# Row gathers of two segment sums: how many blocks ahead of the summing engine they may be issued

## The edit

The two numbers of blocks that a gather may be ahead of the last read block become the sizes of the two rings. The rings, the groups of four, the wait for the landing of the group two before, and all the consumers stay.

```diff
 GROUP, FLIGHT, BEFORE = 4, 4, 2
 TOLD_T = HALF_STEP
-LEAD_A, LEAD_T, TURNS = 16, 16, 8
+RING_A, RING_T = 44, 32
+LEAD_A, LEAD_T, TURNS = RING_A, RING_T, 8
 assert LEAD_A % GROUP == 0 and LEAD_T % GROUP == 0 and P % GROUP == 0
-RING_A, RING_T = 44, 32
```

## The computation

```python
# layer 1: neighbour sums
h = layernorm(x) @ weight + bias
agg = segment_sum(h[src], dst, 3125)
x = x + agg / maximum(degree, 1)
# layer 3: relation sums, 32 relations made of 8 bases
w = einsum('rb,bio->rio', w_comp, bases)
msg = einsum('ni,rio->nro', layernorm(x), w)[src, edge_type_32] * edge_weight1
x = x + relu(segment_sum(msg, dst, 3125))
```

## Baseline

| what | value |
|---|---|
| median of three runs | 2305.2 us |
| the profiled execution | 2295.42 us, its span 2293.5 us |
| mean granted clock of TensorE | 0.85 |
| busy: PE, DVE, POOL, ACT | 74%, 55%, 48%, 31% |
| neighbour sums, first to last gather | 48.2 to 679.9 us |
| relation sums, first to last gather | 1310.7 to 2021.5 us |

### Its profile

How to read it: one execution, slowest core, us unless ns; L and a number is a source line. 1 busy time by engine, 2 the same in 40 slices (tenths; PEclk the granted TensorE clock), 3 DMA queues, 4 the chain that set the end, 5 groups by cost and what they waited for, 6 DMA issues and landing times. The chain is left out here.

```text
span 2293.5 us, 31147 instructions
## 1 busy us (share of the span) xinstructions
PE 1696.9 (74%) x8956; PEld 1342.7 (59%) x8956; DVE 1272.8 (55%) x3728; ACT 700.9 (31%) x1589; POOL 1097.5 (48%) x1127
## 2 busy tenths in 40 slices
PE   2777667677767799999915457777777777776997
PEld 1554345454545576777714446666667666664786
DVE  6777877777778311212147645555555555666235
ACT  1010246655552222222205622222222222223221
POOL 1656766666650666666650165555555555510000
PEclk9788578877799799999957878988888788877999
DMA  5223233333332122232260634444444444521001
GB/s 164 74 69 95 85 98 108 108 100 106 106 88 74 30 70 69 69 90 69 84 156 11 213 114 151 147 154 152 150 150 150 145 129 135 166 58 42 1 1 56
DMA packets 166718, 231.48 MB, mean 101 GB/s; under 512 B 36500, under 2 KB 124854, under 8 KB 163606
## 3 DMA queue, kind: packets, MB, share of 16 engines
q0 software_dynamic: 48592, 108.85, 17.1%
q1 hardware_dynamic: 113328, 115.73, 15.9%
q10 hardware_dynamic: 4630, 4.90, 0.6%
HBM read 176.80 MB, written 105.03 MB: 123 GB/s over the span
## 5 line engine op out<-in xcount | busy, mean ns | idle before, releaser
L484 POOL DMA_INDIRECT edge_rows<-xn_table,visit_source x416 | 399.1, 959 | 421.7 <-ACT held L2294 178.7
L484 POOL DMA_INDIRECT shared_space<-xn_table,edge_source x391 | 400.7, 1025 | 277.2 <-issue 105.2
L2308 PE MATMUL part<-coef,held 128*128 128x128 f32 x2368 | 385.7, 310 | 186.9 <-issue 97.9
L2308 PEld LDWEIGHTS part<-coef,held 128*128 128x128 f32 x2368 | 358.1, 221 | 226.1 <-issue 150.5
L2355 DVE SCALAR_TENSOR_TENSOR window_sums<-window_sums,fine_keep,part 128x256 f32 x592 | 282.4, 477 | 319.8 <-remote 270.9
L878 PE MATMUL part<-shared_space,hot 128*128 x832 | 296.2, 497 | 91.1 <-issue 49.3
L2294 ACT ACTIVATE held<-edge_rows 128x256 f32 x592 | 195.5, 403 | 525.6 <-remote 374.0
L1665 POOL DMA_INDIRECT gall<-attention_table,attention_source x256 | 245.5, 959 | 131.2 <-issue 68.1
L878 PEld LDWEIGHTS part<-shared_space,hot 128*128 128x128 f32 x832 | 180.1, 241 | 154.0 <-issue 130.8
L1326 DVE TENSOR_TENSOR shared_space<-shared_space,part 128x257 f32 x416 | 175.1, 421 | 144.6 <-PE part L878 47.4
L2326 PE MATMUL z_ps<-bases,z 128*128 128x256 f32 x704 | 210.7, 419 | 24.5 <-issue 23.8
(11 more groups left out here) (540 smaller groups left out, 1987.7 us busy)
## 6 DMA issues: line engine op xcount, KB each, us to landing
basis_sums<-window_sums SPq DMA_DIRECT2D x74, 1024.0 KB
z<-basis_sums SPq DMA_DIRECT2D x22, 1024.0 KB
expert_rows<-ys SPq DMA_DIRECT2D x20, 640.0 KB
shared_space<-expert_rows SPq DMA_DIRECT2D x25, 512.0 KB, 4.6
W<-in_L_ffn_W SPq DMA_DIRECT2D x20, 512.0 KB
gall<-attention_digits SPq DMA_DIRECT2D x32, 256.0 KB
edge_rows<-xn_table,visit_source POOLq DMA_INDIRECT x416
shared_space<-xn_table,edge_source POOLq DMA_INDIRECT x391
```

The source lines that it names most:

```text
L484: pool.indirect_dma_start(rows[:, b % ring, 0:D], None, table, bass.IndirectOffsetOnAxis(ap=sources[:, b:b + 1].bitcast(U32), axis=0)).the ...
L2308: mm = nc.tensor.matmul(part[n][:, c * P:(c + 1) * P], held[n][:, c * P:(c + 1) * P], coef[n][:, :, :].rearrange("p b w -> p (b w)"), star ...
```

## On the chip

Run time went up by 1.8%.

| what | before | after |
|---|---|---|
| median of ten runs each | 2304.13 us (2294.9 to 2311.63) | 2345.69 us (2340.76 to 2350.46) |
| ratio, with its 95% interval | | 1.0181 [1.0161, 1.0201] |
| the profiled execution, its span | 2295.42, 2293.5 us | 2343.85, 2341.9 us |
| mean granted clock of TensorE | 0.85 | 0.847 |
| neighbour sums, first to last add | 68.9 to 694.7 us: 625.8 | 69.3 to 729.7 us: 660.4 |

The kernel became 41.6 us slower. The "first to last add" counts from the first start of VectorE's add (L1326 or L2355) to the last. Of the 48.4 us between the two spans, the neighbour sums hold 34.6 us and the relation sums 8.7 us; some 5 us arise between them.

The account below looks back on a forecast made before the run. GpSimd's slack was taken as off the path, with TensorE held in the relation sums by VectorE's coefficients and its own slower clock. Seen starvation of 8.2 us plus an estimated 7 us gave 15 us, 2305 to 2290 us; range 2235 to 2314 us.

Parts of the forecast that it names:

- The change can only take away GpSimd's waits for the consumers: Both sums: only GpSimd's waits for the consumers can go, 178.7 us in the relation sums and 96.9 us in the neighbour sums.
- GpSimd has slack: Both sums: GpSimd's own work is about 537 of 711 us and 504 of 632 us, so its waits are nearly all off the path.
- Starvation that is seen: Consumers lacking rows: ScalarE 8.0 us in the relation sums, TensorE 0.2 us in the neighbour sums; 8.2 us goes.
- 7 us more for what the profile files elsewhere: Consumers' waits for rows that the profile files under "issue" or "remote": an estimated 7 us goes.
- The landing wait of two groups stays: GpSimd's gathers: this wait is unchanged, so no more gathers are in flight than before.
- The strongest other side: DMA queues: gathers meet window sums' stores and loads, VectorE waits 1 us for each of about 25 tiles, giving 2325 us.
- The rival: Unattributed waits are largely rows: up to half of GpSimd's waits come back, time near 2200 us; held for unlikely.
- TensorE's slower clock: Relation sums: it holds TensorE, beside VectorE's coefficients (50.8 us in 36 waits); the lead touches neither.

## Afterwards

### Why the prediction was wrong

The forecast was 2290 us within 2235 to 2314; the kernel took 2345.7 us, 41.6 more than before.

**The main cause.** The lead is the number of blocks that a gather may be ahead of the last block read. The longer lead allows, in each stage, one run of gathers that GpSimd issues back to back until the ring is full: 44 in the neighbour sums and 32 in the relation sums, one per 1.25 us, where it had been 16. Some way into such a run TensorE's own instructions come only now and then, and VectorE and ScalarE, which wait for TensorE's count of finished products, nearly stand still with it. Between 60 and 120 us the changed kernel made 9 adds of the neighbour sums, the old one 34. The 28 extra gathers of the first run take 28 x 1.25 = 35 us, and the neighbour sums became 34.6 us longer (that the two agree so closely may be chance, as will be seen); the 16 of the second take 20 us, and the adds there fell 22 us behind in the opening, of which 13 us came back at the end.

How a stop ends, from the changed kernel's relation sums (start, duration, engine, line; in brackets the idle time before it and its releaser):

```profile
1389.05 0.37 PE L2308 MATMUL part<-coef,held 128*128 128x128 f32 x1 [3.13 <-issue]
...
1391.15 0.37 PE L2308 MATMUL part<-coef,held 128*128 128x128 f32 x1 [1.73 <-issue]
...
1393.25 0.37 PE L2308 MATMUL part<-coef,held 128*128 128x128 f32 x1 [1.73 <-issue]
...
1397.00 0.48 DVE L2355 SCALAR_TENSOR_TENSOR window_sums<-window_sums,fine_keep,part 128x256 f32 x1 [23.33 <-remote]
...
1397.04 1.34 ACT L2294 ACTIVATE held<-edge_rows 128x256 f32 x4 [24.77 <-remote]
```

From 1375.75 to 1393.25 us TensorE's record has eight matmuls, 2.1 to 3.5 us apart, each of 0.37 us, and "issue" means that they waited for nothing that the profile shows. VectorE and ScalarE start 0.17 and 0.21 us after TensorE's matmul of 1396.83 us; the program has both wait at this point for TensorE's count (lines 2353 and 2293). So their "remote" waits are here waits for TensorE.

That the stop goes with a run, and not with the start of a stage, is what the experiments show. With GpSimd held to the old lead until the ring had been filled once, the stop came later, over the gathers that then ran in one piece from 112 to 164 us (5 adds from 120 to 160 us, 18 before), and the kernel still lost 1.67%. With a pause at least every eight gathers and the full lead no gap between two adds was over 9.0 us, and the loss was 0.64%. Against the old lead with the same pauses it was 0.82%, so about 1.0 of the 1.8 points went with the pauses. For the relation sums that split is rough, since with the pauses ScalarE waited 204.3 us for the message that rows had landed, where it was 8.0 us before, and the lead hardly bound any more. The rest, 19 us of the neighbour sums without any long stop, is not settled, so that the run of 44 need not be the whole of the 34.6 us.

A long run is not enough by itself. The changed kernel between 280 and 300 us (PE, PEld, DVE, ACT and POOL with the number of instructions, clock, DMA share, GB/s):

```profile
280.00:300.00 20.00, 13.76 (x30) 8.65 (x31) 17.12 (x41) 5.10 (x20) 15.14 (x15) 0.59 0.32 93
```

GpSimd issued 28 gathers from 265.9 to 305.4 us with no pause as long as 1 us, and VectorE was never idle for 4 us in it; its work there is another step of sorting the attention list. What else must come together is not known.

**Step by step.**

- *The change can only take away GpSimd's waits for the consumers, 178.7 and 96.9 us.* In fact the waits were mostly kept (169.2 us of 178.7 and 81.6 of 96.9). A ring fills once, and from then on a gather again has to wait for a read, however long the lead; a lead moves the waits and removes few of them.
- *GpSimd has slack, so its waits are off the path, and a longer lead makes it idle later and not the end earlier.* This is the step that failed. The slack is real, and the second half of the sentence held: no time was gained. But the step took what GpSimd does in its slack to be free for the others. It isn't: in the opening of a stage the wait for the old lead ended the run after 16 gathers. Spread over the 28 extra gathers of the first sum, the loss is 1.24 us for each.
- *Starvation that is seen costs 8.2 us, with 7 us more for what the profile files elsewhere; together 15 us won.* The seen part was rightly sized (it is 9.9 us after), but the term of the gather run was missing, and with it the sum has the other sign: −15 us expected, +41.6 us measured.
- *The landing wait of two groups stays, so no more gathers are in flight.* It did stay, but with it GpSimd still issues without any pause, since a group has landed before the second after it is due: in the long run the gaps are 0.30 us. It bounds what is in flight, not the length of a run. Awaiting the group just before costs a pause of 2.6 us.
- *The strongest other side: gathers meet the stores of the window sums in the DMA queues, 1 us for each of 25 tiles, 2325 us.* (2305 + 25 is 2330 us; 2325 would be 20 tiles.) The side was right, the mechanism wasn't. Most of the loss lies in the neighbour sums (1.48% with the longer lead there alone, 0.37% with the longer lead in the relation sums alone), and during the stop the DMA engines were busy only 34% of the time. The adds of the relation sums also fall no further behind beyond the opening, where a wait for each tile's store would have added up.
- *The rival: the unattributed waits are largely rows, and up to half of GpSimd's waits come back, 2200 us.* (Half of 276 us would give 2167 us.) The forecast was right not to count on it: where the waits can be followed, they are waits for TensorE and not for rows. But they were the largest waits of the relation sums, 374.0 us of ScalarE in 46 waits, about as many as the 43 times that GpSimd waited for ScalarE, and the forecast put them aside unexplained. They already held the answer. In the kernel before, in the relation sums, twelve gathers ran from 1454.03 to 1468.7 us. Its timeline there:

```profile
1467.78 0.95 POOL L484 DMA_INDIRECT edge_rows<-xn_table,visit_source  x1 [0.30 <-issue]
...
1471.28 0.48 DVE L2355 SCALAR_TENSOR_TENSOR window_sums<-window_sums,fine_keep,part 128x256 f32 x1 [11.16 <-remote]
1471.32 2.56 ACT L2294 ACTIVATE held<-edge_rows 128x256 f32 x8 [14.79 <-remote]
...
1474.66 0.95 POOL L484 DMA_INDIRECT edge_rows<-xn_table,visit_source  x1 [5.94 <-ACT held L2294]
```

VectorE and ScalarE come back 2.6 us after the last gather of the run, having been idle for 11.2 and 14.8 us. The forecast had named TensorE's slower clock as one of the things that hold this stage. The clock of that stretch, in the kernel before (PE, PEld, DVE, ACT, POOL, clock, DMA share, GB/s):

```profile
1460.00:1464.00 4.00, 2.64 (x18) 2.26 (x17) 0.12 (x1) 0.00 (x0) 2.84 (x3) 1.00 0.34 99
1464.00:1468.00 4.00, 1.49 (x6) 0.99 (x6) 0.00 (x0) 0.00 (x0) 3.07 (x4) 0.92 0.34 98
1468.00:1472.00 4.00, 2.21 (x8) 1.67 (x8) 0.72 (x3) 0.68 (x3) 0.72 (x1) 0.50 0.23 66
```

At 1460 to 1464 us VectorE has one instruction while the clock is still at full speed (1.00, which is 2.4 GHz); it is at 0.50 (1.2 GHz) only from 1468 us on. The idle time came first and the slow clock after it. TensorE, too, went from 18 matmuls in 4 us to 6 in the next 4 us, while its clock was still 0.92.

The pauses put this to the test too. With the old lead and a pause at least every eight gathers the relation sums took 686.4 us, where two traces with the old lead and no pauses have 719.0 and 709.1 us; VectorE's "remote" waits there were 139.9 us in place of 270.9. TensorE's waits of the kind "issue" before these products went from 97.9 us in 125 to 58.3 us in 37. The neighbour sums became longer, 639.6 us where two traces without pauses have 625.8 and 618.5. The kernel as a whole was 0.26% faster, by its interval [0.9951, 0.9997] only just. The traces are of different series, so that the 23 to 33 us won and the 14 to 21 us lost are rough.

What exactly the engines share with a run of gathers stays open. The Trainium skill, "SBUF — State Buffer", section "Who interferes with whom", says that TensorE and ScalarE never wait on anyone there and that DMA doesn't contend with a compute engine. In this trace TensorE went from 69 to 20 matmuls in 20 us while gathers were issued back to back, and its gaps are of the kind "issue"; the idle time of VectorE and ScalarE ends with TensorE's count. No wait of TensorE at that memory is shown, so the trace doesn't contradict the rule; but whoever takes from it that a stream of gathers is free for the other engines is wrong here, by 34.6 us in the neighbour sums. The loading of code is a candidate that no experiment touched: between 60 and 125 us one packet of code was fetched in the changed kernel and five in the one before, which can be an effect of the stop as well as its cause. No run is on record without its span and clock taken beside it, so the part of that recording isn't known either.

### What to carry to other kernels

A wait on an engine with slack may do work: before lengthening a lead, ask in how long a run the engine will then issue its gathers, and what the others do meanwhile. Look for it in the kernel at hand first: compare the longest "remote" waits of the consumers, and the gaps of the kind "issue" in TensorE's products, with the times of the gather runs. Where gathers are to run far ahead, try pauses on the way (here 2.6 us after at most eight gathers), and measure what they cost: they shortened one stage and lengthened the other. Don't expect a longer lead to gain more than the starvation that the profile names, here 8 us; this one gained nothing.

### What the runs showed of the hardware that was not expected

- A gather of 128 rows of 1 KB cost GpSimd 0.95 us and a gap of 0.30 us. In the run of twelve that began at 1454.03 us, VectorE stood still from 1460.1 us (1471.28 − 11.16), so after about five gathers; in the run of 44 its first idle time of over 10 us began after 17, and in the 28 gathers from 265.9 us there was none. With 44 in a row the consumers made 9 adds in 60 us, with single idle times of 14.0 and 15.7 us on VectorE and 27.0 us on ScalarE.
- In a stop the durations of TensorE's matmuls stay short (0.37 us) and their starts lie apart, 2.1 to 3.5 us in the relation sums of the changed kernel. In the neighbour sums its record can mislead: the products of 69.06 and 71.17 us stand there, while the next add of the sums came at 90.08 us. The starts of the consumers' instructions tell more there.
- GpSimd's own sequencer was slow at the end of such a run: register steps of line 135, of 0.15 us otherwise, took up to 0.70 us, and the gather after the run of 44 came after 4.65 us of the kind "issue".
- The DMA engines were busy 34% of the time and moved 99 GB/s in the stop, against 26% and 76 GB/s in the same 20 us before. Neither is near full use.
- A pause of 2.6 us after eight gathers or fewer was enough for 10 to 13 adds in every 20 us from 60 to 180 us; the old lead without pauses had 8 to 14.
